# A recommender tower on one core: the eighth one-hot table for three tiles only, its look-up placed between the first Grams

## What was changed

The eighth table (`LATE`) gets the first slot after the gathered ones. For the first tile its rows are gathered by one more indirect DMA, into `late_rows`, and turned with the first tile's last chunk. Its one-hot matrix, look-up and copy cover the 384 samples of the other tiles; the look-up is split in a high half after Gram 0 and a low half after Gram 1. The repeats are made in three pieces: tile 0, tile 1, tiles 2 and 3. Tile 1 is gathered and turned by units, as tiles 2 and 3 are. Layer 3 of the tiles 0 and 1 stands before a Gram instead of after it. The fold takes the chunks 1 and 3 first and signals them (`pair_folded`); layer 1 multiplies these chunks before it waits for the rest.

```diff
-WHOLE_TILES = TILES // 2
+WHOLE_TILES = 1
+LATE_SLOT = FIRST_HOT
+TWICE_TILES = ((0, 1), (1, 2), (2, TILES))
-EARLY = HOT - 1
+LATE = HOT - 1
-ORDER = (("gram", 0), ("turn", 7), ("gram", 1), ("turn", 8), ("gram", 2), ("turn", 9), ("gram", 3),
+ORDER = (("gram", 0), ("look up hi", LATE), ("turn", 6), ("gram", 1), ("look up lo", LATE), ("turn", 7), ("turn", 8),
+         ("gram", 2), ("gram", 3), ("turn", 9),
          ("gram", 4), ("dense", 0), ("pairs a", 0), ("turn", 10), ("gram", 5), ("pairs b", 0), ("turn", 11), ("gram", 6),
-         ("layer 2", 0), ("turn", 12), ("gram", 7), ("layer 3", 0), ("gram", 8), ("dense", 1), ("pairs a", 1), ("turn", 13),
-         ("gram", 9), ("pairs b", 1), ("turn", 14), ("gram", 10), ("layer 2", 1), ("turn", 15), ("turn", 16), ("gram", 11),
-         ("layer 3", 1), ("turn", 17), ("gram", 12), ("dense", 2), ("pairs a", 2), ("pairs b", 2), ("turn", 18),
+         ("layer 2", 0), ("turn", 12), ("layer 3", 0), ("gram", 7), ("gram", 8), ("dense", 1), ("pairs a", 1), ("turn", 13),
+         ("gram", 9), ("pairs b", 1), ("turn", 14), ("gram", 10), ("layer 2", 1), ("turn", 15), ("turn", 16), ("layer 3", 1), ("gram", 11),
+         ("turn", 17), ("gram", 12), ("dense", 2), ("pairs a", 2), ("pairs b", 2), ("turn", 18),
...
+        def looked_up_samples(i):
+            return slice(P if i == LATE else 0, BATCH)
+        def looked_up_count(i):
+            return BATCH - P if i == LATE else BATCH
...
@@ gpsimd @@
+                        if f == LATE_SLOT:
+                            pool.indirect_dma_start(
+                                out=late_rows[:], out_offset=None, in_=hot_tables[LATE],
+                                in_offset=bass.IndirectOffsetOnAxis(ap=late_ids, axis=0),
+                            ).then_inc(rows_landed[t][c], 16)
...
@@ tensor, gram(n) @@
-                if u == 0 and t % (TILES // 2) == 0:
-                    pe.wait_ge(second_copies, 1 + t // (TILES // 2))
+                if u == 0 and t < len(TWICE_TILES):
+                    pe.wait_ge(second_copies, t + 1)
                 if n == 0:
-                    pe.wait_ge(hot_xt_act, (HOT + 1) // 2)
+                    pe.wait_ge(hot_xt_act, LATE // 2 + 1)
+                    pe.wait_ge(hot_xt_dve, LATE // 2)
+                    pe.wait_ge(hot_dve, 2 * HOT)
+                if n == 1:
+                    pe.wait_ge(distances, HOT)
+                if n == UNITS:
                     pe.wait_ge(hot_xt_dve, HOT // 2)
...
@@ tensor, layer_1_pairs @@
+                pe.wait_ge(pair_folded, (t + 1) * UNITS)
+                for n in blocks:
+                    for c in range(1, FOLDED):
+                        pairs(n, c)
                 pe.wait_ge(folded, (t + 1) * UNITS)
                 for n in blocks:
-                    for c in range(FOLDED):
-                        last = pairs(n, c)
-                    last.then_inc(l1_done, 1)
+                    pairs(n, 0).then_inc(l1_done, 1)
...
@@ vector, fold(n) @@
+                take(slice(1, 4, 2), slice(2, 4), slice(2, 5, 2)).then_inc(pair_folded, 1)
                 take(slice(0, 1), slice(0, 1), slice(5, 6)).then_inc(half_folded, 1)
-                take(slice(1, 4, 2), slice(2, 4), slice(2, 5, 2))
                 dve.wait_ge(half_folded, n + 1)
                 take(slice(0, 1), slice(1, 2), slice(6, 7)).then_inc(folded, 1)
...
@@ vector, in ORDER @@
+                elif step == "look up lo":
+                    dve.wait_ge(looked_up, HOT)
+                    move_hot(dve.tensor_copy, LATE).then_inc(hot_xt_dve, 1)
...
@@ scalar, table loop @@
                 cut_hi(i)
+                if i == LATE:
+                    act.wait_ge(looked_up, LATE)
+                    move_hot(act.copy, LATE - 1).then_inc(hot_xt_act, 1)
+                    copy_twice(0)
                 act.wait_ge(distances, i + 1)
...
-            copy_twice(0)
+            copy_twice(1)
             for step, i in ORDER:
                 if step == "gram":
                     gram_out(i)
                     if i == UNITS + 1:
-                        copy_twice(1)
+                        copy_twice(2)
```

More of the change, by code:

```diff
@@ L151, in sem @@
             return ctx.enter_context(nc.semaphore(name))
-        ids_sb = sb("ids_sb", [P, WIDE * TILES + 2 * STREAMED * TILES], I32)
+        ids_sb = sb("ids_sb", [P, WIDE * TILES + 2 * STREAMED * TILES + 1], I32)
+        late_rows = sb("late_rows", [P, D])
         row_numbers = sb("row_numbers", [P, TILES, STREAMED], I32)
@@ L217, in build @@
         half_folded = sem("half_folded")
+        pair_folded = sem("pair_folded")
         second_copies = sem("second_copies")
@@ L235, in chunk_slots @@
         def chunk_slots(c):
-            return range(CHUNK_STARTS[c], CHUNK_STARTS[c + 1])
+            return range(CHUNK_STARTS[c], CHUNK_STARTS[c + 1] + (1 if c == CHUNKS - 1 else 0))
+        def looked_up_samples(i):
+            return slice(P if i == LATE else 0, BATCH)
+        def looked_up_count(i):
+            return BATCH - P if i == LATE else BATCH
         def by_act(k):
@@ L250, in build @@
         wide_ids = ids_sb[:, 0:WIDE * TILES].rearrange("p (t w) -> p t w", w=WIDE)
-        streamed_ids = ids_sb[:, WIDE * TILES:].rearrange("p (e t f) -> p e t f", e=2, t=TILES)
+        late_ids = ids_sb[:, WIDE * TILES + 2 * STREAMED * TILES:]
+        streamed_ids = ids_sb[:, WIDE * TILES:WIDE * TILES + 2 * STREAMED * TILES].rearrange("p (e t f) -> p e t f", e=2, t=TILES)
         def move_chunk(copy, k):
@@ L264, in move_hot @@
         def move_hot(copy, i):
-            return copy(xt[:, :, FIRST_HOT + i], ps_m[:, i % 2, :])
+            slot = LATE_SLOT if i == LATE else FIRST_HOT + 1 + i
+            return copy(xt[:, looked_up_samples(i), slot], ps_m[:, i % 2, 0:looked_up_count(i)])
         def move_gram(copy, n, quads):
@@ L357, in _ @@
                     for f in chunk_slots(c):
-                        if FIRST_STREAMED <= f:
+                        if f == LATE_SLOT:
[3 more added lines that the diff above has]
+                            ).then_inc(rows_landed[t][c], 16)
+                        elif FIRST_STREAMED <= f:
                             if t == 0 and f == FIRST_STREAMED:
@@ L394, in spread_ids, with look_up @@
                 for e in (1, 0):
-                    pe.matmul(ps_g[0:HOT_P, e, i % 2, :], select[:, i, :], hot_ids_r[:],
+                    pe.matmul(ps_g[0:HOT_P, e, i % 2, 0:looked_up_count(i)], select[:, i, :], hot_ids_r[:, looked_up_samples(i)],
                               start=True, stop=True).then_inc(ids_spread, 1)
[L398 to L403, removed]
+            def look_up(i, halves):
+                if hi in halves:
+                    pe.wait_ge(hi_ready, i + 1)
+                    if i >= 2:
+                        pe.wait_ge(hot_xt_dve if i % 2 else hot_xt_act, i // 2)
+                for half in halves:
                     if half is lo:
@@ L412, in look_up @@
                             pe.wait_ge(hot_act, i + 1)
-                        last = pe.matmul(ps_m[:, i % 2, :], half[:, i % 2, c * D:(c + 1) * D], onehot[:, i % 2, c, :],
+                        last = pe.matmul(ps_m[:, i % 2, 0:looked_up_count(i)], half[:, i % 2, c * D:(c + 1) * D],
+                                         onehot[:, i % 2, c, 0:looked_up_count(i)],
                                          start=(half is hi and c == 0), stop=(half is lo and c == HOT_CHUNKS - 1))
-                last.then_inc(looked_up, 1)
+                if lo in halves:
+                    last.then_inc(looked_up, 1)
             def layer_3(t):
@@ L449, in transpose_chunk @@
                 for i, f in enumerate(s):
-                    last = pe.transpose(ps_t[:, k % 2, i * P:(i + 1) * P], rows[:, t, f, :], ident[:])
+                    src = late_rows[:] if f == LATE_SLOT else rows[:, t, f, :]
+                    last = pe.transpose(ps_t[:, k % 2, i * P:(i + 1) * P], src, ident[:])
                 last.then_inc(transposed, 1)
@@ L491, in pairs @@
                     return pe.matmul(l1_block(t, n), w1p_sb[:, c, n * P:(n + 1) * P], z[:, t % 2, PACKED[c][0], :],
-                                     start=False, stop=(c == FOLDED - 1), skip_group_check=True)
+                                     start=False, stop=(c == 0), skip_group_check=True)
                 if t == 0:
                     pe.wait_ge(w1p_landed, 16)
+                pe.wait_ge(pair_folded, (t + 1) * UNITS)
+                for n in blocks:
+                    for c in range(1, FOLDED):
+                        pairs(n, c)
                 pe.wait_ge(folded, (t + 1) * UNITS)
                 for n in blocks:
-                    for c in range(FOLDED):
-                        last = pairs(n, c)
-                    last.then_inc(l1_done, 1)
+                    pairs(n, 0).then_inc(l1_done, 1)
             def layer_2(t):
@@ L521, in _ @@
             spread_ids(1)
-            for i in range(HOT):
-                look_up(i)
```

(35 more changed lines are left out.)

## What the kernel has to compute

```python
e = stack([tbl_f[ids[:, f]] for f in range(26)], axis=1)       # 512 x 26 x 128
combined = concatenate([e, r_dense_x[:, None, :]], axis=1)     # 512 x 27 x 128
interact = einsum('bfd,bgd->bfg', combined, combined)
z = interact[:, triu_i, triu_j]                                # 512 x 351
h = concatenate([z, r_dense_x], axis=1)                        # 512 x 479
h = maximum(h @ W_top1 + b_top1, 0)                            # 512 wide
h = maximum(h @ W_top2 + b_top2, 0)                            # 256 wide
y = h @ W_top3                                                 # 512 x 1
```

## Where the time went without the edit

| | before |
|---|---|
| time, median of 3 runs | 117.79 us (116.38 to 117.80) |
| profiled execution: its time / its span | 116.26 us / 114.4 us |
| TensorE matmul busy | 104.3 us, 91% |
| ScalarE busy | 87.4 us, 76% |
| VectorE busy | 83.5 us, 73% |
| GpSimd busy | 71.1 us, 62% |
| chain that ended last | PE 36%, ACT 33%, DVE 21%, issue 8% |
| granted TensorE clock | full in all slices |

### One profiled run, no edit

The page is one execution under the profiler, slowest core; times in us unless marked ns, Lnnn a source line. Parts: engine busy times, 40 slices in busy tenths (PEclk is TensorE's granted clock), DMA queues, the critical chain, the costliest instruction groups (busy, mean ns, idle before and its releaser), DMA issues.

```text
span 114.4 us, 2491 instructions
## 1 busy us (share of the span) xinstructions
PE 104.3 (91%) x706; PEld 91.0 (80%) x706; DVE 83.5 (73%) x226; ACT 87.4 (76%) x209; POOL 71.1 (62%) x77
## 2 busy tenths in 40 slices
PE   5999999999999989779599989979999899996692
PEld 5967787787877766779599989869998799985690
DVE  5299979999998991389999664783874971959411
ACT  5399999999999996098965699962998943978031
POOL 2777777678777777777767777776777771000000
PEclk9999999999999999999999999999999999999999
DMA  4894563827254367941211211121121121000000
GB/s 52 249 247 117 159 210 86 228 53 224 84 190 154 121 185 188 353 139 60 60 47 47 75 47 47 56 63 51 48 73 50 46 66 32 0 0 0 0 0 1
DMA packets 6131, 11.17 MB, mean 98 GB/s; under 512 B 2308, under 2 KB 3589, under 8 KB 6118
## 3 DMA queue, kind: packets, MB, share of 16 engines
q1 hardware_dynamic: 3830, 6.35, 18.9%
q0 software_dynamic: 2272, 4.66, 14.7%
q10 hardware_dynamic: 16, 0.02, 0.1%
HBM read 11.01 MB, written 0.00 MB: 96 GB/s over the span
## 4 chain that ended last, share of the span: by engine, by line
PE 36%; ACT 33%; DVE 21%; issue 8%; ACTq 0%; DVEq 0%
DVE z L278 12%; PE ps_g L471 11%; ACT distance L672 10%; PE ps_m L491 7%; ACT onehot L677 7%; ACT hi L657 6%; ACT z L278 5%; PE ps_m L511 5%; DVE z L573 3%; PE ps_m L413 3%; PE ps_t L450 3%; PE ps_t L390 3%; DVE onehot L602 2%; PE ps_m L484 2%; ACT xt L712 1%
## 5 line engine op out<-in xcount | busy, mean ns | idle before, releaser
L278 DVE COPY z<-ps_g 32x56 f32<-32x56 f32 x128 | 33.0, 258 | 12.6 <-PE ps_g L471 11.0
L278 ACT COPY z<-ps_g 32x56 f32<-32x56 f32 x128 | 33.2, 260 | 11.4 <-PE ps_g L471 9.9
L361 POOL DMA_INDIRECT rows<-streamed_table_dram,row_numbers x32 | 32.9, 1028 | 9.8 <-issue 9.8
L379 POOL DMA_INDIRECT rows<-streamed_table_dram,row_numbers x31 | 29.3, 944 | 9.4 <-issue 9.4
L471 PE MATMUL ps_g<-xt 128*128 128x112 f32 x256 | 31.4, 276 | 2.0 <-DVE z L278 1.2
L471 PEld LDWEIGHTS ps_g<-xt 128*128 128x128 f32 x256 | 29.8, 192 | 3.0 <-issue 2.8
L602 DVE TENSOR_TENSOR onehot<-ps_g,codes_sb 125x1024 fp32r<-125x1024 f32 (+1 forms) x16 | 23.0, 1476 | 2.1 <-PE ps_g L395 2.1
L413 PE MATMUL ps_m<-onehot,hi 125*128 125x512 f32 x64 | 18.6, 418 | 0.6 <-DVE onehot L602 0.3
L672 ACT ACTIVATE distance<-ps_g,codes_sb 125x512 f32<-125x512 f32 x24 | 14.8, 697 | 2.2 <-PE ps_g L395 1.8
L413 PE MATMUL ps_m<-onehot,lo 125*128 125x512 f32 x64 | 15.9, 391 | 0.0
L413 PEld LDWEIGHTS ps_m<-onehot,hi 125*128 125x128 f32 x64 | 10.8, 188 | 6.1 <-DVE onehot L602 2.0
(11 more groups left out here) (39 smaller groups left out, 79.6 us busy)
## 6 DMA issues: line engine op xcount, KB each, us to landing
table<-tbl_dram SPq DMA_DIRECT2D x8, 448.0 KB
rows<-streamed_table_dram SPq DMA_DIRECT2D x128, 0.5 KB
rows<-streamed_table_dram,row_numbers POOLq DMA_INDIRECT x63, 2.5
w1p_sb<-w_pairs_dram SPq DMA_DIRECT2D x1, 768.0 KB, 6.6
w_sb<-w_dram SPq DMA_DIRECT2D x1, 512.0 KB
table<-tbl_dram SPq DMA_DIRECT2D x8, 52.0 KB
rows<-r_dense_x_dram SPq DMA_DIRECT2D x1, 256.0 KB, 5.9
w1d_sb<-w_dense_dram SPq DMA_DIRECT2D x1, 256.0 KB
```

What stands on the lines that cost most here:

```text
L278: last = copy(dst, src)
L361: pool.indirect_dma_start(out=rows[:, t, f, :], out_offset=None, in_=streamed_table, in_offset=bass.IndirectOffsetOnAxis(ap=row_numbers[:, ...
L379: pool.indirect_dma_start(out=rows[:, t, FIRST_STREAMED + at, :], out_offset=None, in_=streamed_table, in_offset=bass.IndirectOffsetOnAxis ...
```

## Forecast, written ahead of the run

It took PE, ACT and DVE taking turns before the first Gram, then Gram-bank copies and PE's work, as bounds; 117.8 - 0.5 - 0.3, with a few tenths if gathers slip less, made 116.7 us, range 115.0 to 118.0.

## Measured

Run time went up by 0.88%.

| | before | with the change |
|---|---|---|
| median of 20 runs each, same session | 116.34 us (116.07 to 118.72) | 117.64 us (117.14 to 120.42) |
| ratio to before | | 1.0088, 95% interval 1.005 to 1.0127 |
| profiled execution: time / span | 116.26 / 114.4 us | 117.36 / 115.6 us |
| mean granted TensorE clock of it | 1.000 | 0.984 |
| matmul, VectorE, ScalarE, GpSimd busy | 104.3, 83.5, 87.4, 71.1 us | 104.9, 85.1, 88.4, 73.1 us |

The change makes the kernel 0.9% slower, about 1.0 us by the ratio and 1.2 us by the two profiled spans. The median of before here is 1.4 us under that of its first three runs, which scatter over 1.4 us. The ratio leaves out executions that took over 1.5% longer than the fastest of the same kernel.

A forecast was written before the change was run, and what follows sets the result against it.

The forecast's parts named there:

- a lead at the first Gram: First Gram released at about 42.4 instead of 46.41, 4 us earlier; 1.2 to 1.9 us left at first tile's pairs.
- two small savings from the order: Layer 3 ahead of the Gram removes the 0.50 us wait for y at 91.23; early pairs save 0.2 to 0.3.
- the base of the sum: The 117.8 us from which the forecast subtracted 0.5 and 0.3 us.
- The step that failed: Last tile's second unit: gather lands about 2 us after issue, one more costs 1.25; rows at 88.3, turn at 88.30.
- the 0.3 more that led to 116.7: End of the sum: a few tenths off if the gathers slip less, making 116.7 us.
- The look-up between the Grams: Look-up, three quarters as wide, comes back between Grams 0, 1 and 2, costing about 3.2 us of PE.
- The named way to a slower kernel: Layer 3 ahead of Grams 7 and 11: PE waits up to 1.5 us each; about 119.5 us, over 2% slower 0.07.
- The other half of that way: Added gather delays every later turn by 1.25 us; with the PE waits, about 119.5 us.
- The saving of 0.5 us: Third tile's dense product: layer 3 ahead of the Gram takes away the 0.50 us wait for y at 91.23.
- The last pairs: At the end, pairs that start before the last fold save 0.2 to 0.3 us.

## Afterwards

### Why the prediction was wrong

The forecast was 116.7 us, about 1 us faster than the 117.79 us of the first three runs, with a lead at the first Gram that GpSimd's gathers would use up, and two small savings from the order. Measured was a kernel 0.9% slower (ratio 1.0088, 1.005 to 1.0127). That its 117.64 us lies within 1 us of the forecast is luck: the kernel before, at 116.34 us, was 1.4 us faster than the base of the sum.

**The main cause.** GpSimd's gathers, one more of them and some of them slower, reach the last tile 2.2 us later, and TensorE's turn of that tile's second unit waits for them: it starts at 89.84 us instead of 88.30. With that one gather taken off GpSimd (a plain load of other rows in its place) and all else of the change kept, the kernel ran as before (ratio 0.9996, 0.9943 to 1.0049), 1.1 us faster than with it. With two gathers added to the kernel before and nothing else, the same turn started at 90.33 and the kernel was 1.5 us slower (0.5 to 2.5). The clock is not the cause: in executions at full clock the changed kernel had spans of 115.3 to 115.7 us, and the kernel before, in a later session, 114.3 to 114.5 us.

**The step that failed.** The prediction said that a gather lands about 2 us after its issue and that one more of them makes the sequence slip by 1.25 us, so that the rows come at 88.3, exactly where the turn starts anyway, and only the lead is lost. Both terms were too small. From issue to landing it is 2.5 us (median, both traces); the 2 us were read off the burst in the DMA slices, and the landing comes later. The slip was 2.19 us (85.08 to 87.27): 1.25 for the added gather and 0.94 because other gathers ran longer. Instead of 88.3 the rows came at 89.8. Before, they came at about 85.08 + 2.5 = 87.6, so the slack was 0.7 us; the slip had to exceed that, and it did by 1.5. The sum had a further fault: 117.8 - 0.5 - 0.3 is 117.0, and the 0.3 more that led to 116.7 were for gathers that slip less, where they slipped more. The Trainium skill, "DMA: Bandwidth & Descriptors", section "Anatomy of one DMA", puts the fixed part of a DMA at about 2.0 us, mostly the receipt of the write; the trace has 2.5 us from the start of GpSimd's instruction of 0.94 us to the landing, which is more, and it is this measured time that the slack is worked out from.

**The lead at the first Gram.** That it comes early and is not kept was right: 3.7 us at the first Gram (4 forecast), 0.6 us at the first tile's pairs (1.2 to 1.9 forecast). The look-up between the Grams cost TensorE 4.2 us (3.2 forecast), as the clock was lowered after 1.79 us of idle time. But the clock is not what ate the lead. An execution of the changed kernel with layer 3 moved back kept the full clock there, had the look-up done in 3.3 us, and then waited 2.46 us for the second tile's gathers until 52.57 us. In the kernel before, TensorE waited for that tile's rows until 51.21 us, with two Grams done either way:

```profile
51.21 0.65 PE L450 MATMUL ps_t<-ident,rows 128*128 128x128 f32 x4 [0.58 <-DMA rows<-streamed_table_dram,row_numbers]
```

So the gathers cut the lead for the first time at the second tile.

**The order of layer 3.** The named way to a slower kernel, TensorE waiting for ScalarE's layer 2 output with no Gram to cover it, is in the trace (1.17 and 0.22 us) and costs a lead of 0.55 us by the second tile's pairs. It doesn't reach the end: with layer 3 moved back the turn still started at 89.78 and the ratio was 1.0111 (1.001 to 1.0213). The other half of that way, the added gather delaying the later turns, is what happened. The saving of 0.5 us that was forecast from the new order is not shown. The wait for y ahead of the third tile's dense product is gone, and the delay falls from 1.54 us at the turn to 0.87 us at that product; but with layer 3 moved back the product started just as early (92.05 us, against 92.10) and without a wait. The late turn covers that wait in either order.

**The last pairs.** The prediction took 0.2 to 0.3 us off the end for products that start before the fold is done. They do start earlier, 0.29 us after the fold's first step instead of 0.49. But all blocks' last chunks now come at the end, so no block is finished before the ninth of the twelve products, and VectorE's first copy out of a block comes 2.31 us after the first product instead of 0.97. Layer 2 starts 3.17 us after the first product instead of 2.78, and the sum is a loss of 0.2 us (fold to layer 2: 3.46 us against 3.27). Putting only the products' order back made the kernel 1.2 us slower yet (ratio 1.0193). In its trace the first product came 0.42 us later behind the fold, and the clock fell after the longer wait; four of the five executions behind that ratio had a mean clock below full. That run doesn't say what both halves put back would give; this wasn't tried.

**What stays open.** About 0.2 us of the delay between the last pairs and the end is told from two traces only. Of the executions that were not traced, only the mean clock is known, and not behind which wait it fell.

### What to carry to other kernels

An engine that issues gathers back to back sets the pace of everything behind it. Before adding to such a sequence, take each consumer's slack from the trace (start of the consumer, less issue, less the measured issue-to-landing time), because the engine's busy share (62% here) doesn't show that it had 0.7 us left. A lead won early is worth only what the next fixed arrival lets through. And a reordering that starts work earlier should be judged by when its first finished result comes.

### What the runs showed of the hardware

VectorE's subtraction of a table's high part holds up GpSimd's gathers. Timelines of both engines at the eighth table, first the kernel before, then the changed one:

```profile
41.53 1.21 DVE L561 TENSOR_TENSOR lo<-table,hi 125x1024 fp32r<-125x1024 f32 x1
...
42.30 1.25 POOL L361 DMA_INDIRECT rows<-streamed_table_dram,row_numbers  x1 [0.30 <-issue]
```

```profile
41.13 1.22 DVE L597 TENSOR_TENSOR lo<-table,hi 125x1024 fp32r<-125x1024 f32 x1
...
41.21 1.96 POOL L400 DMA_INDIRECT rows<-streamed_table_dram,row_numbers  x1 [0.30 <-issue]
```

A gather's instruction takes 0.94 us. In both kernels every longer one up to 44 us, but for the very first, overlaps one of these subtractions and ends 0.8 us after it: here 43.55 against 42.74, and 43.17 against 42.35. Seven of the eight subtractions do this; the eighth, at 16.64 us in the kernel before, began 0.01 us ahead of a gather that took its usual time. Beside VectorE's copies and one-hot comparisons the gathers kept to 0.94 us, and beside the later predicated copies of 0.2 us each too, or nearly (0.99 at most). So a gather that starts 0.08 us behind the start of the subtraction loses 1.02 us, and one that starts late in it 0.31. A gather that is under way when the subtraction starts keeps its 0.94 us (41.05 to 41.99 us in the kernel before). The change makes the eighth table's comparison shorter (2.21 us instead of 2.87), which moves the subtraction to the start of a gather, and that alone gives 0.7 of the 0.94 us by which the gathers slipped beyond the added one. The same 1.96 us stood in the kernel with the late gather taken away, which is why its gathers still came 0.8 us later than before. The subtraction reads two operands in SBUF; the Trainium skill, "SBUF — State Buffer", section "SBUF: two separate sides", says that such an instruction contends with a GpSimd instruction that reads SBUF for a port pair that one of them holds for the whole instruction. The trace agrees in that a gather ends only after the subtraction, by 0.8 us. It shows no wait the other way: the subtraction took 1.20 to 1.27 us each time, also where a gather was under way when it began. That the operands are the reason was not tried on the chip.

TensorE's clock fell from full speed (2.4 GHz) to 1.2 GHz for a few us behind single waits in some executions and not in others. In the traces of the changed kernel and of the experiments it fell after waits of 1.79, 1.82, 1.88, 1.91, 2.00 and 2.04 us, and it stayed at full speed after 1.79 and 2.46 us with layer 3 moved back, and after 2.17 us with the old order of the products:

```profile
42.92 2.04 PE L501 MATMUL ps_g<-xt 128*128 128x112 f32 x16 [2.17 <-ACT xt L700]
```

So the length of the wait alone does not tell whether the clock falls. Where other arrivals set the pace a fall mostly cost nothing: of the 15 executions behind the changed kernel's ratio, six at full clock had spans of 115.3 to 115.7 us, and of nine with a mean clock of 0.985 six had the same and three 115.8 to 116.7. In the kernel before it did cost: in a later session 17 executions at full clock had spans of 114.3 to 114.5 us, and eight with a mean clock of 0.985 had 115.8 to 116.1. At the end of the kernel, where nothing is left to absorb it, six products took 1.3 us longer (2.77 us instead of 1.50) with the old order of the products.
